# Attention over edges: the transposed one-hots made by a DMA broadcast and a comparison on VectorE instead of TensorE transposes

### What is the reference?

```python
xl = (x @ Wl).reshape(-1, HEADS, C)
xr = (x @ Wr).reshape(-1, HEADS, C)
h = jax.nn.leaky_relu(xl[src] + xr[dst], NEG_SLOPE)
e = jnp.einsum('ehc,hc->eh', h, att)
m = jax.ops.segment_max(e, dst, num_segments=N_NODES)
ex = jnp.exp(e - m[dst])
denom = jax.ops.segment_sum(ex, dst, num_segments=N_NODES)
alpha = ex / (denom[dst] + 1e-16)
msg = alpha[..., None] * xl[src]
out = jax.ops.segment_sum(msg, dst, num_segments=N_NODES)
```

### What was edited?

The destination of each edge relative to its window (`rel`) is computed with the lists of edges and stored to a DRAM table `rel_tab`. For each batch SyncE issues four DMAs that spread a group's 256 values over all 128 partitions of the buffer of `ot`; VectorE compares them in place with the partition's own row number modulo 64. PE's transposes and ScalarE's copies go away, the units alone use the three banks, and the one-hot with edges on the partitions is 64 columns wide instead of twice the same 64. The penalties' DMAs follow those of the destinations on SyncE's queue. Two semaphores are folded into others. The diff, cut to its core:

```diff
-UNITS = [("z", 0), ("z", 1), ("z", 2), ("z", 3), ("ot", 0), ("z", 4), ("z", 5), ("z", 6), ("z", 7), ("ot", 1)]
...
-        onehot = view(z_hT, "onehot", [P, 4, BT, 2 * WD], FR)
+        onehot = view(z_hT, "onehot", [P, 4, BT, WD])
-        ot = view(z_ot, "ot", [P, 2, LANES * CE], FR)
+        ot, rel_all = view(z_ot, "ot", [P, 2, LANES * CE], FR), view(z_ot, "rel_all", [P, 2, LANES * CE])
...
+        def unit(i, n):
+            return 2 * LANES * i + n
...
-            sp.wait_ge(S["pen_tab_in"], 32)
+            sp.wait_ge(S["pen_ready"], 2)
+            for b in range(2):
+                sp.dma_start(rel_tab[b * HG:(b + 1) * HG, :], rel[:, b, :]).then_inc(S["pen_tab_in"], 16)
+            sp.wait_ge(S["pen_tab_in"], 64)
+            sp.wait_ge(S["spread_p"], 3)
             sp.wait_ge(S["cur_zero"], 2)
+
+            def destinations(i):
+                for j in range(LANES):
+                    sp.dma_start(rel_all[:, i % 2, j * CE:(j + 1) * CE],
+                                 rel_tab[NB * j + i, :].partition_broadcast(P)).then_inc(rel_in[i % 2], 16)
+
+            for s in range(2):
+                sp.wait_ge(xr_moved[s], 64 * NT // 2)
+            destinations(0)
+            destinations(1)
             for i in range(NB):
+                if i >= 2:
+                    sp.wait_ge(S["unit_ready"], unit(i - 1, 0))
+                    destinations(i)
                 if i >= 2:
                     sp.wait_ge(S["x_ready"], i - 1)
                 for j in range(LANES):
...
-            def transposed_onehot(i, hf):
-                n = unit["ot", i, hf]
-                act.wait_ge(S["unit_ready"], n + 1)
-                a.copy(ot[:, i % 2, hf * D:(hf + 1) * D], ps[:, n % Z_BANKS, :]).then_inc(S["unit_done"], 1)
...
+                v.scalar_tensor_tensor(rel[:], win[:].unsqueeze(2).broadcast_to([HG, 2, CE]), -float(WD), lst_f[:, :, 0, :],
+                                       ALU.mult, ALU.add).then_inc(S["pen_ready"], 1)
...
                 v.tensor_tensor(onehot[:, i % 4].rearrange("p (j k) d -> p j k d", j=LANES),
-                                iota2[:].unsqueeze(1).unsqueeze(1).broadcast_to([P, LANES, 2, 2 * WD]),
-                                d.unsqueeze(3).broadcast_to([P, LANES, 2, 2 * WD]), ALU.is_equal).then_inc(S["o_ready"], 1)
+                                iota[:, 0:WD].unsqueeze(1).unsqueeze(1).broadcast_to([P, LANES, 2, WD]),
+                                d.unsqueeze(3).broadcast_to([P, LANES, 2, WD]), ALU.is_equal).then_inc(S["o_ready"], 1)
+
+            def onehot_T(i):
+
+                dve.wait_ge(rel_in[i % 2], 64 * (i // 2 + 1))
+                v.tensor_scalar(ot[:, i % 2, :], rel_all[:, i % 2, :], row_of[:, 0:1], None, ALU.is_equal).then_inc(S["ot_ready"], 1)
...
+            onehot_T(0)
             build_onehot(0)
+            onehot_T(1)
             build_onehot(1)
...
                 weigh_rows(i)
+                if i + 2 < NB:
+                    onehot_T(i + 2)
...
-            def onehot_T(i, hf):
-
-                n = unit["ot", i, hf]
-                pe.wait_ge(S["o_ready"], i + 1)
-                need(pe, S["unit_done"], n - Z_BANKS + 1)
-                for q in range(BT // 2):
-                    m = tm.matmul(ps[:, n % Z_BANKS, q * P:(q + 1) * P].bitcast(FR), onehot[:, i % 4, hf * BT // 2 + q, :], ident_r[:],
-                                  start=True, stop=True, is_transpose=True)
-                m.then_inc(S["unit_ready"], 1)
...
                 if cp == 0:
-                    pe.wait_ge(S["unit_done"], unit["ot", i, j // 2] + 1)
+                    pe.wait_ge(S["ot_ready"], i + 1)
...
-                        m = tm.matmul(ps[b * WD:(b + 1) * WD, 4 + j, 0:SW], onehot[:, i % 4, u, b * WD:(b + 1) * WD].bitcast(F32),
+                        m = tm.matmul(ps[b * WD:(b + 1) * WD, 4 + j, 0:SW], onehot[:, i % 4, u, :],
```

More of the change, by code:

```diff
@@ L79, in gnn_kernel @@
         ea_pad = dram("ea_pad", [EP, ED])
-        pen_tab = dram("pen_tab", [NG, CE])
+        pen_tab, rel_tab = dram("pen_tab", [NG, CE]), dram("rel_tab", [NG, CE])
         xl_tab, x2_tab = dram("xl_tab", [NP, RW]), dram("x2_tab", [NP, D])
@@ L94, in gnn_kernel @@
         ident, ident_r = put(base, "ident", [P, P]), put(base, "ident_r", [P, P], FR)
-        iota, iota2 = put(base, "iota", [P, P]), put(base, "iota2", [P, 2 * WD])
+        iota, row_of = put(base, "iota", [P, P]), put(base, "row_of", [P, 1])
         ones = put(base, "ones", [P, P])
@@ L149, in gnn_kernel @@
         xr_now = view(z_now, "xr_now", [P, LANES, D], FR)
-        onehot = view(z_hT, "onehot", [P, 4, BT, 2 * WD], FR)
-        assert 4 * BT * 2 * WD <= FC * NP
-        ot = view(z_ot, "ot", [P, 2, LANES * CE], FR)
+        onehot = view(z_hT, "onehot", [P, 4, BT, WD])
+        assert 4 * BT * WD <= FC * NP
+        ot, rel_all = view(z_ot, "ot", [P, 2, LANES * CE], FR), view(z_ot, "rel_all", [P, 2, LANES * CE])
         acc = view(z_acc, "acc", [P, NW + LANES - 1, SW])
@@ L175, in gnn_kernel @@
         att_bc = put(rp, "att_bc", [P, D])
+        rel = view(rp[0], "rel", [HG, 2, CE])
         lst_i = put(rp, "lst_i", [HG, 2, 2, CE], I32)
@@ L241, in gnn_kernel @@
         names = """w_in1 par_in par2_in bc_in pad_in ea_pad_in cst cstv
[L242 to L245, removed]
+        ends_in ends_ready spread_p cols_ready row_p  tab_ready gcol_in lists_in lists_f listT lists_ready
+        rows_ready  pen_ready pen_tab_in
+        ot_ready var_ready root_ready zt_ready ztT hT_ready xl_mm xr_mm xl_cp xr_cp xr_dve xl_zero xl_lin
+        cur_zero o_ready unit_ready unit_done xr_staged sc_done x_ready exp_done ex_p ex_ready
         d_ready f_p f_ready w_done sum_done cur_done slot_done
@@ L255, in gnn_kernel @@
         pen_in = [sem(f"pen_in{i}") for i in range(2)]
+        rel_in = [sem(f"rel_in{i}") for i in range(2)]
         ea_in = [sem(f"ea_in{i}") for i in range(4)]
@@ L334, in _ @@
             sp.wait_ge(S["xr_staged"], NG)
-            sp.wait_ge(S["unit_ready"], len(unit))
+            sp.wait_ge(S["unit_ready"], unit(NB, 0))
             for c in range(FC):
@@ L448, in _ @@
             g.memset(cur[:], 0.0).then_inc(S["cur_zero"], 1)
-            g.memset(acc[:], 0.0).then_inc(S["acc_zero"], 1)
+            g.memset(acc[:], 0.0).then_inc(S["cur_zero"], 1)
             pool.wait_ge(S["cols_ready"], 1)
@@ L465, in _ @@
                 pool.wait_ge(half, NT // 2 * 16)
-            pool.wait_ge(S["pen_tab_in"], 32)
+            pool.wait_ge(S["pen_tab_in"], 64)
             pool.wait_ge(S["ztT"], NT)
@@ L472, in go_ahead @@
                 elif u < LANES + 2:
-                    pool.wait_ge(S["unit_ready"], unit["z", i - 1, 2 * (u - LANES) + 1] + 1)
+                    pool.wait_ge(S["unit_ready"], unit(i - 1, 2 * (u - LANES) + 1) + 1)
                 elif u == LANES + 2:
@@ L573, in stage_rows @@
                 if i:
-                    act.wait_ge(S["unit_ready"], unit["z", i - 1, LANES + j] + 1)
+                    act.wait_ge(S["unit_ready"], unit(i - 1, LANES + j) + 1)
                 a.copy(xr_now[:, j, :].unsqueeze(1), xr_tab[:, bass.ds(w, 1), :].bitcast(F32)).then_inc(S["xr_staged"], 1)
             def leaky(i, n):
-                at, j, cp = unit["z", i, n], n % LANES, n // LANES
+                at, j, cp = unit(i, n), n % LANES, n // LANES
                 act.wait_ge(S["unit_ready"], at + 1)
@@ L608, in _ @@
                 act.wait_ge(xr_moved[s], 64 * NT // 2)
-            act.wait_ge(S["acc_zero"], 1)
+            act.wait_ge(S["cur_zero"], 3)
             for j in range(LANES):
                 stage_rows(0, j)
-            transposed_onehot(0, 0)
-            transposed_onehot(0, 1)
             for i in range(NB + 1):
@@ L628, in _ @@
                     leaky(i, 3)
-                if more:
-                    transposed_onehot(i + 1, 0)
                 if i > 1:
@@ L638, in _ @@
                         stage_rows(i + 1, j)
-                if more:
-                    transposed_onehot(i + 1, 1)
             for j in range(LANES):
@@ L758, in _ @@
             link(v.tensor_copy(iota[:], iota_i[:]))
-            link(v.tensor_copy(iota2[:].rearrange("p (b d) -> p b d", b=2), iota[:, 0:WD].unsqueeze(1).broadcast_to([P, 2, WD])))
             def window_rows():
@@ L780, in window_columns @@
                 link(v.tensor_copy(gcol[:], gcol_i[:]))
+                link(v.tensor_scalar(gcol_i[:], gcol_i[:], WD - 1, None, ALU.bitwise_and))
+                v.tensor_copy(row_of[:], gcol_i[:, 0:1])
                 dve.wait_ge(S["spread_p"], 1)
@@ L810, in window_tables @@
                 v.tensor_copy(win_i[:], ps[0:1, 7, 0:NG]).then_inc(S["tab_ready"], 1)
-                v.tensor_copy(winf[:], ps[0:1, 7, 0:NG]).then_inc(S["row_ready"], 1)
+                v.tensor_copy(winf[:], ps[0:1, 7, 0:NG]).then_inc(S["rows_ready"], 1)
             def window_spread():
@@ L880, in lane_rows @@
                 v.tensor_copy(slot_i[:], slotf[:]).then_inc(S["tab_ready"], 1)
```

(19 more changed lines are left out.)

### What does the profiler show before the change?

One profiled execution on the slowest core, in us unless ns is written; L12 is line 12 of the kernel. 1 busy time (PEld: TensorE's weight loads), 2 busy tenths in 40 slices (PEclk: granted clock), 3 DMA queues, 4 the chain that ended last, 5 costly groups with the idle time before them and its releaser, 6 DMA issues.

```text
span 1971.2 us, 31970 instructions
## 1 busy us (share of the span) xinstructions
PE 1641.8 (83%) x10190; PEld 976.5 (50%) x10190; DVE 1014.5 (51%) x1973; ACT 856.0 (43%) x1901; POOL 835.4 (42%) x751
## 2 busy tenths in 40 slices
PE   5967999999999899819999978777777778788995
PEld 2435666666666666614444644444434444444543
DVE  5414776667766667664000235556556565562205
ACT  1215666656666656514011114445445444452323
POOL 3034776666676666220000015555555555550000
PEclk9968999999999989959999988889998888889997
DMA  9553555555555545550000066666666666660001
GB/s 313 142 148 105 143 142 145 141 150 140 145 141 148 148 130 141 169 169 7 0 0 0 0 158 187 195 177 182 179 188 176 169 172 177 164 173 21 0 0 52
DMA packets 130159, 253.26 MB, mean 128 GB/s; under 512 B 63396, under 2 KB 70284, under 8 KB 129290
## 3 DMA queue, kind: packets, MB, share of 16 engines
q0 software_dynamic: 56864, 188.89, 34.3%
q1 hardware_dynamic: 72778, 61.86, 10.9%
q10 hardware_dynamic: 352, 0.48, 0.1%
HBM read 232.48 MB, written 18.74 MB: 127 GB/s over the span
## 4 chain that ended last, share of the span: by engine, by line
PE 64%; another core or an unknown queue 12%; DVE 8%; ACT 6%; issue 5%; DMA 3%; DVEq 1%; SPq 1%; POOL 0%; ACTq 0%; POOLq 0%
PE ps L1386 9%; PE ps L1497 8%; PE ps L1478 7%; PE ps L1465 7%; PE ps L1507 6%; PE ps L1333 5%; PE ps L1341 4%; PE ps L1352 4%; PE ps L1558 3%; PE ps L1544 3%; PE ps L1310 2%; PE ps L1487 2%; ACT zr L581 2%; DVE rows L1158 2%
## 5 line engine op out<-in xcount | busy, mean ns | idle before, releaser
L484 POOL DMA_INDIRECT gat<-xl_tab,src_idx x352 | 459.9, 1306 | 297.6 <-PE ps L1341 95.8
L504 POOL DMA_INDIRECT rows<-x_tab,src_idx x352 | 341.5, 970 | 576.4 <-DMA x_tab<-vrow 313.2
L1158 DVE TENSOR_TENSOR rows<-rows,ps 128x512 f32<-128x512 f32 x352 | 240.9, 685 | 236.1 <-remote 122.3
L1507 PE MATMUL ps<-rows,onehot 128*64 128x256 f32 x1408 | 233.5, 444 | 123.1 <-ACT rows L689 105.2
L581 ACT ACTIVATE zr<-ps 128x512 f32<-128x512 f32 x352 | 205.5, 593 | 203.6 <-PE ps L1341 187.5
L689 ACT ACTIVATE rows<-rows 128x512 f32<-128x512 f32 x352 | 222.4, 632 | 73.7 <-DVE rows L1158 52.8
L1333 PE MATMUL ps<-ident_r,gat_r 128*128 128x128 f32 x1408 | 183.5, 249 | 40.0 <-issue 20.6
L1507 PEld LDWEIGHTS ps<-rows,onehot 128*64 128x64 f32 x1408 | 89.2, 151 | 248.4 <-ACT rows L689 128.7
L1012 DVE TENSOR_TENSOR gat<-gat 128x1024 f32<-128x1024 f32 x176 | 203.6, 1220 | 3.1 <-ACT gat L591 3.1
L1333 PEld LDWEIGHTS ps<-ident_r,gat_r 128*128 128x128 f32 x1408 | 148.9, 142 | 98.7 <-issue 61.9
L1341 PE MATMUL ps<-ot,xr_now 128*128 128x256 f32 x704 | 172.6, 325 | 10.7 <-issue 10.5
(11 more groups left out here) (264 smaller groups left out, 2021.6 us busy)
## 6 DMA issues: line engine op xcount, KB each, us to landing
ea_g<-ea_pad SPq DMA_DIRECT2D x176, 64.0 KB
ea_pad<-in_edge_attr_dram SPq DMA_DIRECT2D x1, 10000.0 KB, 34.5
gat<-xl_tab,src_idx POOLq DMA_INDIRECT x352
rows<-x_tab,src_idx POOLq DMA_INDIRECT x352
W_sb<-in_L_gnn_W_dram SPq DMA_DIRECT2D x4, 1024.0 KB, 9.2
W_sb<-in_L_gnn_W_dram SPq DMA_DIRECT2D x16, 256.0 KB, 5.1
pen<-pen_tab SPq DMA_DIRECT2D x176, 8.0 KB
xl_tab<-xl_sb SPq DMA_DIRECT2D x10, 264.0 KB, 2.3
```

The costliest lines, as they stand in the source:

```text
L484: g.indirect_dma_start(out=gat[:, ring_of(i, u), :], out_offset=None, in_=xl_tab[:, :], in_offset=bass.IndirectOffsetOnAxis(ap=src_idx[:, ...
L504: g.indirect_dma_start(out=rows2[:, t % RING, :], out_offset=None, in_=x2_tab[:, :], in_offset=bass.IndirectOffsetOnAxis(ap=src_idx[:, t:t ...
L1158: v.tensor_tensor(rows2[:, t % RING, :], rows2[:, t % RING, :], ps[:, pr_bank[t % 4], :], ALU.add).then_inc(S["t_ready"], 1)
L1507: m = tm.matmul(ps[b * WD:(b + 1) * WD, SUM_BANK[G % 3], 0:SB], onehot2[:, G % 4, k, :], rows2[:, t % RING, b * SB:(b + 1) * SB], start=(k ...
```

### What were the times without the change?

| | |
|---|---|
| time, median of 3 runs | 1963.49 us (1960.22 to 1965.14) |
| profiled execution, its time | 1972.93 us |
| its span in the profile | 1971.2 us |
| PE busy over the span | 1641.8 us (83%) |
| DVE (VectorE) busy | 1014.5 us (51%) |
| ACT (ScalarE) busy | 856.0 us (43%) |
| POOL (GpSimd) busy | 835.4 us (42%) |
| DMA packets, volume | 130159, 253.26 MB |

### What was expected?

The prediction took PE, busy about 92% in attention, as close to the bound, with the loop from scores through scans and exponential to weighted rows also binding. Terms: -15 - 9 + 4 = -20 us, giving 1943 us, range 1918 to 1964.

### Did it help?

The edit hardly moved the run time (+0.45%).

The changed kernel took 1973.32 us (median of 25 runs, 1965.47 to 1987.74) against 1963.62 us (25 runs) for the kernel before: a ratio of 1.0045, 95% interval 1.0029 to 1.0062, so slower by 9.7 us. The forecast was 1943 us.

A forecast was written before the change was run, and what follows sets the result against it.

The forecast's parts named there:

- PE loses eight transposes a batch and ScalarE two copies, worth 15 + 9 us over 44 batches.: Attention batches: two bursts of four transposes leave PE, saving 15 us; two ACT copies of 0.59 us go, saving 9 us.
- The first burst ends just before PE waits for the exponential, so its 0.29 us partly turns into waiting.: Attention batch, before PE's exponential wait: removing four transposes gains only part of 0.29 us; both bursts counted as 15 us.
- VectorE's comparison is off the path.: 128x1024 comparison once a batch, at most 1.22 us, where DVE waits 2.8 us for sums, a batch ahead of its reader.
- 22.5 MB of DMA broadcasts of the destinations are off the path.: Attention stage: 512 KB more a batch, 34 GB/s on top of 144, engines 53% busy; no cost expected there.
- About 4 us are lost at the start.: At the start, two batches of broadcasts go ahead of the first gathers, DMA 76% busy: about 4 us lost.
- If slower, then because the packets delay the gathers.: Gathers, eight a batch, 1.33 us of POOL each: 0.4 us more a batch beyond the gain gives 1980 us; slower 0.12.
- After every batch all engines resume about 2 us late, untouched by the change.: After each attention batch PE, DVE and ACT resume together about 2 us late; the change leaves this as it is.

### Why was the prediction wrong?

The main cause of the outcome: PE did the first burst of four transposes just ahead of its wait for the exponential. Without it PE idles there 0.87 us in one piece, where it had idled 0.46 us on average, and behind that piece the granted TensorE clock falls from 1.00 to 0.50 (from 2.4 to 1.2 GHz) in more than every second batch. 23 of 40 batches hold such a stretch, against 3 before, and a batch that does is 1.87 us longer (16.44 against 14.57 us). That costs 43 us and more than uses up the 29 us that the change gains in the same 40 batches.

Two runs show the cause apart from the rest of the change. With the kernel before left as it was, but for its first burst and ScalarE's copy of it moved from ahead of the wait to behind the last units, 31 batches had the stretch and the kernel took 2009.24 us against 1961.05. With the changed kernel and twelve useless transposes put ahead of the wait, 2 batches had it and the kernel took 1949.53 us against the same 1961.05: 0.7% less than the kernel before, where the changed kernel took 0.45% more.

What these runs show is that PE's work at this place keeps the clock up. That the length of the one idle piece decides is not shown, and the traces speak against it. In 17 of the 37 full-clock batches of the kernel before, PE was idle for 0.74 to 0.88 us in one piece some 2 us into the batch, and no fall came. Its idle time in 600 us was 50.5 us in all, hardly less than the changed kernel's 54.5.

Point by point:

- *PE loses eight transposes a batch and ScalarE two copies, worth 15 + 9 us over 44 batches.* Right in kind and too low: at full clock a batch fell from 15.29 to 14.57 us, 0.72 us, which would be 32 us over 44. How it splits between PE and ScalarE was not measured.
- *The first burst ends just before PE waits for the exponential, so its 0.29 us partly turns into waiting.* This is the step that failed. It was counted as a gain that is not made. Over 600 us PE's wait for the exponential rose from 15.5 to 31.7 us, and what this did to the clock was left out of the sum altogether: the sum had no term for it, and its times came from a stretch in which nearly every batch ran at full clock. With the clock's term put in, 29 us gained, 43 lost and 8 no longer lost give 6 us more over 40 batches, and the last addition of the attention came 8.4 us later in the trace (851.5 against 843.1 us); the medians differ by 9.7.
- *VectorE's comparison is off the path.* Right. It takes 0.75 us (at most 1.22 had been allowed), the narrower one-hot 0.69 in place of 1.22, and VectorE still waits 3.0 us for the sums behind it.
- *22.5 MB of DMA broadcasts of the destinations are off the path.* Right as far as could be measured. The DMA share rose from 0.53 to about 0.6, and without the broadcasts the kernel took 1969.69 us, 0.4% more than the kernel before, with 24 slow batches and full-clock batches of 14.57 us, the same as with them.
- *About 4 us are lost at the start.* Not settled: the end of the second batch came 1.2 us later (194.36 against 193.14 us), but among the traces of the changed kernel and its five variants, whose starts are alike, it lies anywhere from 187.03 to 194.36 us.
- *If slower, then because the packets delay the gathers.* It did get slower, but not for this reason: the gathers' descriptors took 1295 ns of GpSimd each against 1306, and taking the broadcasts away did not bring the time back.
- *After every batch all engines resume about 2 us late, untouched by the change.* It held: VectorE's first scan waited 61.7 us over 550 us in the changed kernel and 63.4 before. What holds them up is still not known.

The Trainium skill's page "TensorE: Matmul & The Clock Gate" says in its section "What's actually happening" that "the default state is throttled, and activity releases the throttle", and in the section "A second HAM failure mode: psum-queue depth-cycling" it tells of a kernel in which frequent short idle times between groups of matmuls make the clock go to and fro between its two levels. The changed kernel's trace agrees: in 21 of the 23 batches that lose the clock no idle piece is longer than 0.88 us, and the clock is either 1.00 or 0.50 within the same batch.

What stays open: which of the batches lose the clock, and how much idle time there is too much. In the changed kernel the batches that start at 256.8 and 287.8 us have the same idle pieces to 0.01 us (0.20, 0.87 and 0.20 us), and only the second loses the clock. Four transposes left 0.56 us at the wait, and 21 batches lost it; the kernel before has waits of 0.55 to 0.58 us there in 11 of its full-clock batches. Twelve transposes did help. No size between was run. Nor was a useful piece of PE's work put at that place in the changed kernel.

### What carries over to other kernels?

Where PE is busy nine tenths of the time at full clock, as here, work taken off it does not only shorten the batch: if it stood just ahead of a wait, it becomes a longer idle piece, and the clock can fall behind that. Before taking such work away, look at the wait behind it and ask what else PE could do there; here the place of four transposes a batch, with the copy of their result, was worth 48 us (2009.24 against 1961.05). After a change, compare batches of the same granted clock first and count the slow ones, since a mean hides a gain and a loss of the same size.

### What did the runs show of the hardware?

- PE can fall to half clock without having been idle for as long as 1 us: with 0.87 us at the wait and some 0.2 us on either side, PE's busy share over a full-clock batch was 13.35/14.6 = 91%, as in the kernel before (14.0/15.35 = 91%), and yet 23 batches in 40 lost the clock. The busy share of a batch tells nothing of it, and neither does the longest idle piece alone, since the kernel before kept the clock with pieces of up to 0.88 us elsewhere in the batch.
- PE work that nothing uses made a kernel faster: twelve transposes in each batch ahead of the wait, 0.9933 of the kernel before's time against 1.0045 without them (1949.53 and 1973.32 us).
- VectorE compared 128x1024 against a value per partition in 747 ns, where a comparison or product of two tensors of the same size took 1219 to 1222 ns.
